# A dense feed forward of eight experts made sparse, and a mixture whose down weights all stay on chip

## The diff under test

`ffn` becomes sparse in the manner of `mixture`: rows are routed to their two experts, there are 39 tiles of 128 gathered rows in plain fp32 (not in three fp32r products), and the shared part stays dense, as 24 up units over 512 rows and 16 down units over 128 rows. `order()` interleaves shared units with routing steps, with tiles, and, for the last twelve units, with the reading back of the two accumulators. Six weight buffers lie over the loaded weights and over the tables of the routing. In `mixture`, the down weights of all 16 experts are loaded once at the stage's start, a tile's load shrinks to the up weights, and TensorE reads the tile's expert number into a register to address them. Small buffers are moved, and the routing tables are loaded earlier. The diff, cut to its core:

```diff
+    E, TOP, W, SW = 8, 2, 176, 704
+    S, NT = B * P, 512
+    NGR, TB = S // NT, NT // P
+    TILES = (S * TOP + E * (P - 1)) // P
+    COLS = TILES + TILES % 2
+    PERE = S // P
+    ROW = D + E
     PAD = E + 8 - TOP
-    R = 2
+    PAIRS = B // 2
+    RW, RX, RY = 6, 6, 4
...
+    def shared_order():
+        units = [("up", n) for n in range(NC + 2)]
+        for g in range(NGR):
+            units += [("down", g * TB + n) for n in range(TB)]
+            units += [("up", n) for n in range((g + 1) * NC + 2, min((g + 2) * NC + 2, NU + 1))]
+        return units
+
+    FIRST, HOLD = 14, 12
+
+    def half(n):
+        return lines_of[:, n * Q * D:(n + 1) * Q * D]
+
+    def order():
+        shared = shared_order()
+        yield ("route", 0)
+        for n, unit in enumerate(shared[:FIRST]):
+            yield unit
+            if n < 7:
+                yield ("route", n + 1)
+            if n == 9:
+                yield ("route", 8)
+        rest, last = shared[FIRST:-HOLD], shared[-HOLD:]
+        for i in range(TILES + 2):
+            yield ("tile", i)
+            for n in range(i * len(rest) // (TILES + 2), (i + 1) * len(rest) // (TILES + 2)):
+                yield rest[n]
+        for n, unit in enumerate(last):
+            yield unit
+            if 4 <= n < 8:
+                yield ("join", n - 4)
+            if 8 <= n < 11:
+                yield ("moments", n - 8)
+        yield ("moments", 3)
...
+            for i in range(TILES):
+                if i == 3:
+                    sp.wait_ge(list_made, 1)
+                reached(sp, edown_done, i - RW + 1)
+                e = sp.value_load(owner_int[0:1, i:i + 1], min_val=0, max_val=E - 1)
+                sp.dma_start(w[i % RW], A["f_wb"][bass.ds(e, 1)].rearrange("o p n -> (o p) n")).then_inc(
+                    w_loaded[i % RW], 16)
...
+            for n in range(4):
+                for k, to in enumerate((ctx[:, n * Q * D:(n + 1) * Q * D], half(n))):
+                    sp.dma_start(to.rearrange("p (b d) -> p b d", b=Q),
+                                 acc[k][n * Q * P:(n + 1) * Q * P].rearrange("(b p) d -> p b d", b=Q)).then_inc(
+                                     x_back[n], 16)
...
+            def scatter(i):
+                pool.wait_ge(y_ready, i + 1)
+                reached(pool, y_added[i % 2], 16 * (i // 2))
+                nc.gpsimd.indirect_dma_start(
+                    acc[i % 2], bass.IndirectOffsetOnAxis(index[:, i:i + 1], 0), y[i % RY], None,
+                    compute_op=ALU.add).then_inc(y_added[i % 2], 16)
+
+            def join(n):
+                pool.wait_ge(x_back[n], 32)
+                nc.gpsimd.tensor_tensor(half(n), half(n), ctx[:, n * Q * D:(n + 1) * Q * D], ALU.add).then_inc(x_summed, 1)
...
+            def shared_up(n):
+                if n == NU:
+                    return
+                g, k = UPS[n]
+                at, m = CH[k]
+                cols = slice(g * NT, (g + 1) * NT)
+                if g == 0:
+                    pe.wait_ge(up_split, 2)
+                pe.wait_ge(xT_split, (g + 1) * 2)
+                reached(pe, gg_ready, n)
                 for c in range(KC):
-                    m = nc.tensor.transpose(x_ps[:, 0, c * P:(c + 1) * P], xin[:, c * P:(c + 1) * P], ident[:])
+                    r = split_product(nc, g_ps[0:m], (up_hi[:, c, at:at + m], up_lo[:, c, at:at + m]),
+                                      (xT_hi[:, c, cols], xT_lo[:, c, cols]), c == 0, c == KC - 1)
+                r.then_inc(g_made, 1)
+                reached(pe, h_ready, n)
+                for c in range(KC):
+                    r = split_product(nc, u_ps[0:m], (up_hi[:, c, SW + at:SW + at + m], up_lo[:, c, SW + at:SW + at + m]),
+                                      (xT_hi[:, c, cols], xT_lo[:, c, cols]), c == 0, c == KC - 1)
+                r.then_inc(u_made, 1)
+
+            def shared_down(n):
+                g, tb = n // TB, n % TB
+                pe.wait_ge(h_split, (g + 1) * NC)
+                pe.wait_ge(down_split, 1)
+                reached(pe, shared_added, n - 1)
+                for k, (at, m) in enumerate(CH):
+                    j, cols = (g * NC + k) % RING, slice(tb * P, (tb + 1) * P)
+                    r = split_product(nc, y_ps[n % 2][:, 0:D], (hT_hi[j][0:m, cols], hT_lo[j][0:m, cols]),
+                                      (down_hi[0:m, k], down_lo[0:m, k]), k == 0, k == NC - 1)
+                r.then_inc(down_done, 1)
...
+            def tile(i):
+                if i == 0:
+                    turn(0)
+                if i + 1 < TILES:
+                    turn(i + 1)
+                if i < TILES:
+                    j = i % RW
+                    w13 = w[j][:, 0:OW2].rearrange("p (c n) -> p c n", c=KC)
+                    pe.wait_ge(w_loaded[j], 16 * (i // RW + 1))
+                    pe.wait_ge(xT_copied, i + 1)
+                    if i == 0:
+                        pe.wait_ge(slot_ready, 1)
+                    reached(pe, hid_ready, i)
+                    for c in range(KC):
+                        m = nc.tensor.matmul(h_ps[:, 0:2 * W], xT[i % 2][:, c], w13[:, c], start=(c == 0), stop=(c == KC - 1))
+                    m.then_inc(eup_made, 1)
+                if 1 <= i < TILES + 1:
+                    pe.wait_ge(hid_ready, i)
+                    if i == 1:
+                        pe.wait_ge(index_ready, 1)
+                    reached(pe, ehT_copied, i - 1)
+                    for c in range(2):
+                        m = nc.tensor.transpose(hT_ps[:, c * P:(c + 1) * P], hid[(i - 1) % 2][:, c * P:(c + 1) * P], ident[:])
+                    m.then_inc(hid_turned, 1)
+                if i >= 2:
+                    n = i - 2
+                    w2 = w[n % RW][:, OW2:WROW].rearrange("p (c n) -> p c n", c=2)
+                    pe.wait_ge(ehT_copied, n + 1)
+                    reached(pe, y_ready, n)
+                    nc.tensor.matmul(e_ps[:, 0:D], ehT[n % 2][:, 0], w2[:, 0], start=True, stop=False)
+                    nc.tensor.matmul(e_ps[:, 0:D], ehT[n % 2][0:W - P, 1], w2[0:W - P, 1], start=False,
+                                     stop=True).then_inc(edown_done, 1)
...
-    OW2, OB1 = KC * IC * 2 * P, KC * IC * 2 * P + IC * D
+    OB1 = KC * IC * 2 * P
...
+    w2 = room.sb("w2_all", [P, E, IC, D])
...
+            sp.dma_start(w2[:], A["m_w2"]).then_inc(w2_loaded, 16)
...
-                reached(sp, down_done, i - RW + 1)
+                reached(sp, up_made, (i - RW + 1) * IC)
+                reached(sp, b_ready, (i - RW + 1) * IC)
                 e = sp.value_load(owner_int[0:1, i:i + 1], min_val=0, max_val=E - 1)
                 sp.dma_start(w[i % RW][:], A["m_wb"][bass.ds(e, 1)].rearrange("o p n -> (o p) n")).then_inc(
                     w_loaded[i % RW], 16)
...
-                    w2 = w[(i - 1) % RW][:, OW2:OB1].rearrange("p (c n) -> p c n", c=IC)
+                    e = pe.value_load(owner_int[0:1, i - 1:i], min_val=0, max_val=E - 1)
                     pe.wait_ge(act_ready, i * IC)
                     reached(pe, y_ready, i - 2)
                     for n in range(HT):
                         for c in range(IC):
                             m = nc.tensor.matmul(y_ps[(i - 1) % 2][:, n * D:(n + 1) * D],
-                                                 act_[(i - 1) % 2][:, c, n * P:(n + 1) * P], w2[:, c],
+                                                 act_[(i - 1) % 2][:, c, n * P:(n + 1) * P],
+                                                 w2[:, bass.ds(e, 1), c].rearrange("p o n -> p (o n)"),
                                                  start=(c == 0), stop=(c == IC - 1))
                     m.then_inc(down_done, 1)
```

More of the change, by code:

```diff
@@ L898, in ffn @@
[L898 to L942, removed]
@@ new lines, in ffn @@
+    CH = [(at, min(P, SW - at)) for at in range(0, SW, P)]
+    NC = len(CH)
+    RING = NC + 2
+    rows = nc.dram_tensor("c_rows", [S + 2 * P, ROW], F32, kind="Internal").ap()
+    acc = [nc.dram_tensor(f"c_acc{n}", [S + 2 * P, D], F32, kind="Internal").ap() for n in range(2)]
+    up, down = room.early["up"], room.early["down"]
+    w_router, tri, tab = room.early["f_router"], room.early["m_tri"], room.early["m_tab"]
+    iota = tab[:, 0:P]
+    ids = tab[:, P:P + B]
+    limits = tab[:, P + B:P + B + PERE]
@@ new lines, in ffn @@
+    minus_ids = tab[:, P + B + PERE:P + 2 * B + PERE]
+    padrow = tab[:, P + 2 * B + PERE:P + 2 * B + PERE + COLS]
+    up_hi, up_lo = (room.sb(f"up_{n}", [P, KC, 2 * SW], F32R) for n in ("hi", "lo"))
+    down_hi, down_lo = (room.sb(f"down_{n}", [P, NC, D], F32R) for n in ("hi", "lo"))
+    xT_hi, xT_lo = (room.sb(f"xT_{n}", [P, KC, S], F32R) for n in ("hi", "lo"))
+    xr = [room.sb(f"xr{j}", [P, KC, 2, P]) for j in range(2)]
+    hT_hi, hT_lo = ([room.sb(f"hT_{n}{j}", [P, NT], F32R) for j in range(RING)] for n in ("hi", "lo"))
@@ new lines, in ffn @@
+    th = room.sb("th", [P, NT])
+    hT = [room.sb(f"hT{j}", [P, NT]) for j in range(2)]
+    ctx = room.early["ctx"]
```

(254 more changed lines are left out.)

452 lines of the change are left out of this document (270 added, 182 removed).

## The program it belongs to

```python
def _L0_ffn_ref(hidden_states, gate_w, shared_gate_w, shared_gate_up_w, shared_down_w, w13, w2):
    # HIDDEN 256, NUM_EXPERTS 8, TOP_K 2, MOE_INTER 176, SHARED_INTER 704
    x = hidden_states.reshape(-1, orig_shape[-1])
    shared = _silu_and_mul(x @ shared_gate_up_w.T) @ shared_down_w.T
    shared = shared * jax.nn.sigmoid(x @ shared_gate_w.T)
    probs = jax.nn.softmax((x @ gate_w.T).astype(jnp.float32), axis=-1)
    routing_weights, selected_experts = jax.lax.top_k(probs, TOP_K)
    for e in range(E):
        w_e = jnp.where(selected_experts == e, routing_weights, 0.0).sum(-1)
        h = _silu_and_mul(x @ w13[e].T) @ w2[e].T
        combined = combined + w_e[:, None] * h.astype(jnp.float32)
    return (shared + combined).reshape(orig_shape)

def _L1_ffn_ref(x, norm_w, gate_w, gate_b, w1, b1, w2, b2):
    # 16 experts, TOP_K 4, inner width 256, M = 2048 rows
    h = jnp.einsum('mh,eoh->emo', t, w1) + b1[:, None, :]
    ...
    y = jnp.einsum('emi,edi->emd', act, w2) + b2[:, None, :]
    return x + jnp.einsum('me,emd->md', G, y).reshape(B, S, H)
...
x = _layernorm(x + _L0_ffn_ref(...)); ...; x = _layernorm(x + _L1_ffn_ref(...))
```

## Baseline

| | us |
|---|---|
| time, median of 3 runs | 1909.96 (1905.35 to 1915.94) |
| the profiled execution's own time | 1910.87 |
| its span | 1909.1 |
| TensorE matmuls busy (PE) | 1525.6 (80%) |
| VectorE busy (DVE) | 1230.9 (64%) |
| ScalarE busy (ACT) | 953.1 (50%) |
| GpSimd busy (POOL) | 669.7 (35%) |

### Its profile

One profiled execution on the slowest core, in us unless ns is written; L12 is line 12 of the kernel. 1 busy time (PEld: TensorE's weight loads), 2 busy tenths in 40 slices (PEclk: granted clock), 3 DMA queues, 4 the chain that ended last, 5 costly groups with the idle time before them and its releaser, 6 DMA issues. The chain is left out here.

```text
span 1909.1 us, 32164 instructions
## 1 busy us (share of the span) xinstructions
PE 1525.6 (80%) x10264; PEld 1264.3 (66%) x10264; DVE 1230.9 (64%) x3126; ACT 953.1 (50%) x2372; POOL 669.7 (35%) x566
## 2 busy tenths in 40 slices
PE   6889999999983599999679999997711478988881
PEld 5677888888872255554479999985510358777771
DVE  4556656556654777776566666655699577766664
ACT  5666666676662277777623333324443354333331
POOL 3545665665661111110020000002245006766661
PEclk9999999999996699999889999997955559999995
DMA  3110000000001622331000000001000139999995
GB/s 121 56 47 32 1 1 1 1 1 1 1 1 55 210 71 69 76 78 27 1 1 1 0 0 0 0 1 45 1 0 0 65 116 289 302 294 290 276 268 148
DMA packets 64100, 140.88 MB, mean 74 GB/s; under 512 B 7152, under 2 KB 44160, under 8 KB 61664
## 3 DMA queue, kind: packets, MB, share of 16 engines
q1 hardware_dynamic: 48368, 117.69, 18.9%
q0 software_dynamic: 15168, 21.37, 5.6%
q10 hardware_dynamic: 432, 0.20, 0.0%
HBM read 112.73 MB, written 25.97 MB: 73 GB/s over the span
## 5 line engine op out<-in xcount | busy, mean ns | idle before, releaser
L297 POOL TENSOR_TENSOR all_ctx<-all_ctx,A_sin 128x512 f32<-128x512 f32 x128 | 165.3, 1292 | 234.1 <-ACT all_ctx L327 234.1
L835 DVE TENSOR_REDUCE B_negmax<-bank 128x2 f32<-128x512 f32 x256 | 165.5, 688 | 58.7 <-PE bank L757 56.2
L684 ACT ACTIVATE B_pr<-bank 128x512 f32<-128x512 f32 x256 | 147.9, 602 | 69.2 <-PE bank L748 67.1
L1869 PE MATMUL bank<-F_xT,F_w 128*128 128x128 f32 x1264 | 162.0, 283 | 8.8 <-DMA F_w<-in_m_wb 8.6
L991 ACT ACTIVATE all_ctx<-bank 128x176 f32<-128x176 f32 (+2 forms) x176 | 58.2, 331 | 214.2 <-PE bank L182 205.5
L326 ACT COPY all_ctx<-bank 64x512 f32<-64x512 f32 x128 | 74.7, 584 | 179.5 <-DVE A_qT L490 176.4
L1869 PEld LDWEIGHTS bank<-F_xT,F_w 128*128 128x128 f32 x1264 | 152.8, 198 | 14.2 <-DMA F_w<-in_m_wb 13.4
L1706 POOL DMA_INDIRECT acc<-all_ctx,F_index x79 | 126.1, 1596 | 72.1 <-ACT all_ctx L1780 29.1
L180 PE MATMUL bank<-C_up_hi,C_xT_hi 128*128 128x352 f32 (+2 forms) x352 | 124.0, 352 | 13.0 <-POOL C_down_lo L962 10.3
L757 PE MATMUL bank<-B_KS,B_QS 128*128 128x256 bf16 x512 | 104.8, 290 | 36.1 <-DVE B_negmax L835 21.4
L181 PE MATMUL bank<-C_up_lo,C_xT_hi 128*128 128x352 f32 (+2 forms) x352 | 120.0, 341 | 0.0
(11 more groups left out here) (333 smaller groups left out, 4598.0 us busy)
## 6 DMA issues: line engine op xcount, KB each, us to landing
F_w<-in_m_wb SPq DMA_DIRECT2D x79, 770.0 KB, 6.5
spread<-B_part SPq DMA_DIRECT2D x16, 384.0 KB, 2.8
BC_up<-in_f_up SPq DMA_DIRECT2D x1, 4224.0 KB, 17.0
all_ctx<-in_wqk SPq DMA_DIRECT2D x16, 256.0 KB, 3.3
B_KS<-spread SPq DMA_DIRECT2D x16, 192.0 KB
B_QS<-spread SPq DMA_DIRECT2D x16, 192.0 KB
BC_down<-in_f_down SPq DMA_DIRECT2D x1, 2176.0 KB, 21.9
rows<-F_t SPq DMA_DIRECT2D x1, 2176.0 KB, 8.2
```

Source lines behind the costliest of these rows:

```text
L297: nc.gpsimd.tensor_tensor(to, to, sin[:, None, :].to_broadcast([P, BG, P]), ALU.mult).then_inc(turned[i], 1)
L684: nc.scalar.activation(pr[h % (2 * HB)][:], s_ps[h % 2][:], ACT.Exp).then_inc(p_ready, 1)
L835: nc.vector.tensor_reduce(negmax[:, :, g], m_ps[g % 2][:], AX.X, ALU.max, negate=True).then_inc(max_ready, 1)
L1869: m = nc.tensor.matmul(up_ps[i % 2 * IC + ic][:, h * T:(h + 1) * T], w1[:, c, ic, h], xT[i % 2][:, c], start=(c == 0), stop=(c == KC - 1))
```

## On the chip

The kernel now needs 5.5% less time.

The kernel after takes 1804.85 us, median of 4 runs (1801.44 to 1808.92), against 1910.13 us before (1905.35 to 1915.94): a ratio of 0.9454, 95% interval 0.943 to 0.9478. That is 105 us less, where 42 us were forecast.

The account below looks back on a forecast made before the run. The prediction took TensorE to bound the feed forward and full DMA the mixture. Feed forward from 345 to 315 us gains 30 us, the mixture 12 us: 1868 us, range 1810 to 1920.

Parts of the forecast that it names:

- both mechanisms: Less TensorE work in the feed forward, gain 30 us; smaller weight loads in the DMA-full mixture, gain 12 us.
- Four terms of the sum: Forecast sizes: dense feed forward 345 us, sparse one 315 us, mixture gain 12 us; nothing stated for ahead of it.
- dense stage: Feed forward before the change: TensorE's own, about 345 us with one block to drain and the norm.
- sparse stage: Feed forward after the change: 315 us, from setup 30, routing 60, tiles with shared units 185, tail 40.
- the stretch of expert tiles: Sparse feed forward: the tiles with their shared units take 185 us.
- Setup: Opening of the sparse feed forward, which starts with transposes and weight splits: 30 us.
- the routing under the first units: Sparse feed forward: routing takes 60 us, with shared units filling part of the wait.
- the tail: End of the sparse feed forward, where the accumulators come back before the norm: 40 us.
- priced a tile at 3.4 us: Sparse feed forward: an expert tile costs slightly less than the mixture's 3.5 us; 39 tiles take 132 us.
- The price of a column, 0.43 ns: TensorE in the dense feed forward, about 47,000 columns a block; used to price the shared part at 96 us.
- chains through single buffers: Slower case, chance 0.17: tiles at 5.5 us instead of 4.5, together with register stalls costing 80 us, about 1947 us.
- The deduction for reading the expert's number into a register: Mixture: the read in TensorE's queue takes back some of the 40 us of waits, leaving 12 us gain.

## Looking back

### Why the prediction was wrong

The direction held, and so did both mechanisms, less work for TensorE in the feed forward and fewer bytes for the DMA in the mixture; the size did not: 42 us were forecast and 105 us came. The main cause of the gain is that the feed forward's stage, whose middle TensorE fills before and after the change, has so much less for TensorE to do: its matmuls were busy for 263.0 us instead of 335.9, and the stage went from 371.1 to 300.5 us. With this part of the change alone the kernel took 1832.87 us instead of 1906.6. That TensorE's work is what counts there was shown by computing the up product of every expert tile twice: 46 us more of matmuls made the kernel 46.4 us longer. The other part is the mixture, 28.0 us.

Four terms of the sum were mis-sized, all in the same direction (dense stage 21 us, sparse stage 20, mixture 16, ahead of it 7); together they are the 63 us that were missing, to 1 us. The largest single miss is the stretch of expert tiles in the sparse stage, 146.5 us instead of 185.

- I took the dense stage at about 345 us from its first transposes. From these, at 933.4 us, to the next stage's first copy at 1299.0 us it was 365.6 us. I counted one block to drain after the last transposes at 1240.2 us, but the transposes run a block ahead of the products, and a block's down products run in the block after it: 58.8 us followed, not some 38. That is 21 us of gain that I did not see, in a stretch that the trace of before showed.
- I took the sparse stage at 315 us; it ended 295 us after the same point, which lies 5.5 us behind the reciprocal of the norm ahead. Setup took 23 us instead of 30 (from the last start of the norm ahead at 923.9 us, 2 us before that point, to the first up product at 946.7), the routing under the first units 70 instead of 60, the tail from the last gate at 1163.7 us to the next stage 57 instead of 40. The stretch of tiles with their shared units, from the first gate to the last, took 146.5 us instead of 185, and that is where the step failed. Of these 38.5 us, 24 are the tiles (38 steps of 2.84 us are 108 us, and I had 132 for the 39 tiles) and 14 the shared units and waits between them (39 us, and I had left 53). I priced a tile at 3.4 us, a little under a tile of the mixture, for which I had added the busy times of three groups, 278.3 us for 79 tiles. The records of pipelined matmuls overlap, so the sum exceeds the time they fill: from 1600 to 1800 us of the mixture before, TensorE was busy for 169.6 of 200 us, and at 3.79 us a tile that is 3.2 us a tile. And I took off too little for the fewer up columns: the two more transposes that come with them are cheap, as a transposed column costs less than half of a product's (below, two transposes of 128 columns 0.22 us start to start, a product of 256 columns 0.53). The timeline of the kernel after has the prices of a tile (TensorE: start, length, what):

```profile
1104.53 0.44 PE L1251 MATMUL bank<-all_ident,all_ctx 128*128 128x128 f32 x2
1104.81 1.35 PE L1268 MATMUL bank<-C_lines,C_xT 128*128 128x352 f32 x4
1105.99 0.38 PE L1276 MATMUL bank<-all_ident,C_hid 128*128 128x128 f32 x2
1106.21 0.60 PE L1283 MATMUL bank<-C_lines,C_ehT 128*128 128x256 f32 x2
1106.74 0.70 PE L1284 MATMUL bank<-C_lines,C_ehT 48*128 48x256 f32 x2
1107.37 0.44 PE L1251 MATMUL bank<-all_ident,all_ctx 128*128 128x128 f32 x2
```

  From one start to the same line's next it is 2.84 us, though the lengths add up to 3.47: a start-to-start time is a price, a length is not. 38 steps at 2.84 us leave 38.6 of the 146.5 us, about 2.6 us for each of the 15 units, and TensorE waited only 3.6 us for gathers. The Trainium skill says on its page "Perfetto Trace Analysis", section "Identifying the Most-Contended Engine", that the busy share of matmuls is not a good measure of how close TensorE is to its limit, because pipelined instructions look smaller in the trace. The trace agrees that busy time is a poor measure, but here the records look longer than their price and not smaller, 3.47 us of lengths in 2.84 us.
- The price of a column, 0.43 ns, rested on about 47,000 columns in a dense block. The records of the dense stage come to about 41,000 (1,056 up products, 816 down products, 304 transposes and the router's for 16 blocks), which is 0.50 ns a column and some 110 us for the shared part instead of 96. This error worked against the gain, and the others outweighed it.
- I feared that chains through single buffers would hold the tiles up. With shared units between the tiles they did not bind. With the 15 units all ahead of the first tile, the tiles ran at 3.60 us instead of 2.84 with TensorE waiting for gathers, and the kernel took 1843.62 us, 38.8 us more; whether the DMA's rate or the chain from a tile's result over its scatter to a later tile's gather sets that pace stays open. Laid between the tiles, the units use that time. So over a third of the gain of this kernel hangs on the order of its units, a term that the prediction did not have.
- I forecast 12 us for the mixture, and it gave 28.0 us. The mechanism was right: loading the unused third of the weights again with each tile, all else kept, made the kernel 33.7 us longer and TensorE's waits for gathers 48.0 us instead of 24.0. The deduction for reading the expert's number into a register was wrong, as the product behind it waits no longer than before (1.1 us in all, 1.0 before). And I took only part of the waits as a gain, but the busy time of TensorE's two products shrank too, from 245 to 238 us; with the unused third loaded again it was 245 us.
- Ahead of the feed forward I forecast nothing, and 7.4 us came. The load of its weights during cross attention shrank from 6.4 to 2.2 MB, and TensorE's wait of 6.09 us for the first row shift vanished; with a load made large again it came back at 4.88 us, and 2.5 of the 4.8 us that cross attention had gained were lost. The other 2.6 us of the 7.4 lie in self attention, which the change does not touch.

### What to carry to other kernels

Price TensorE's work by start-to-start times of a repeated line, or by the union in a window, not by adding the busy times of groups; and read a stage's end from the next stage's first instruction, not from the last one of an early step. Where tiles by themselves would wait for their gathers, put work that needs no DMA between the tiles: here 15 such units added 9.6 us among the tiles (146.5 us with them, 136.9 without), and with all of them ahead of the tiles the kernel took 38.8 us more. When the DMA is full, the bytes of one transfer are paid by another: cutting a third of each tile's weights shortened the waits for gathers, and loading it again brought them back.

### What the runs showed of the hardware

The DMA engines stayed near full when a third of the weight bytes went. In 1600 to 1700 us of the kernel after, the queues' share of the 16 engines (kind: packets, MB, share):

```profile
q1 hardware_dynamic: 4177, 15.27, 50.4%
q0 software_dynamic: 5629, 7.95, 43.1%
```

The gathers and scatters, rows of about 1 KB, held the engines 43.1% of the time for 7.95 MB, the weight loads 50.4% for 15.27 MB: per byte the rows cost 1.6 times as much (5.4% against 3.3% for a MB). The Trainium skill, page "DMA: Bandwidth & Descriptors", section "Measured (HBM→SBUF, 128 partitions, SWDGE, issued from GpSimd)", has the same direction for the size of a transfer: it gives 138 GB/s for 64 KB in one transfer and 341 GB/s for 1 MB. The trace agrees as far as it goes, with about 184 GB/s of engine time (7.95 MB in 43.1 us) for the rows, some 135 KB in a transfer, and 303 GB/s for the loads of 514 KB; here both kinds ran at once, so neither was measured alone.

The same stretch before, with loads of 770 KB, shows that a full share is not a fixed rate:

```profile
q1 hardware_dynamic: 4154, 22.75, 63.9%
q0 software_dynamic: 5248, 7.37, 36.0%
```

That is 356 GB/s for the loads and 205 GB/s for the rows. Fewer bytes moved after the change and each of them held the engines longer, so the share, 1.00 and then 0.94, does not tell what cutting the bytes is worth.
